# Decoder layer on eight cores: cross heads in 32 adjacent rows, keys stacked by DMAs, plain down products, six experts for both sequences at once, and written orders

**Trace summary.** The page is one execution under the profiler, slowest core; times in us unless marked ns, Lnnn a source line. Parts: engine busy times, 40 slices in busy tenths (PEclk is TensorE's granted clock), DMA queues, the critical chain, the costliest instruction groups (busy, mean ns, idle before and its releaser), DMA issues.

```text
span 261.1 us, 4572 instructions; the slowest of 8 cores (250.5 to 261.1 us)
## 1 busy us (share of the span) xinstructions
PE 235.9 (90%) x1848; PEld 193.6 (74%) x1848; DVE 160.0 (61%) x314; ACT 109.8 (42%) x200; POOL 80.2 (31%) x107
## 2 busy tenths in 40 slices
PE   5996999999999979999998895998999989988992
PEld 3783779776886646687645694995989988888881
DVE  0315343423895955889882286888856987777742
ACT  1061345231136886326568721343544533333310
POOL 8404011113000120042232274652735346443301
PEclk9998589955999999999999998999999999999998
DMA  4699500000006930600000410444500002872000
GB/s 107 159 252 350 170 3 0 3 1 0 0 4 241 363 122 3 228 15 0 4 0 3 187 56 0 147 187 176 216 3 1 3 1 51 295 282 117 0 0 18
DMA packets 9276, 24.58 MB, mean 94 GB/s; under 512 B 1546, under 2 KB 5816, under 8 KB 7848
## 3 DMA queue, kind: packets, MB, share of 16 engines
q1 hardware_dynamic: 8876, 23.91, 26.8%
q10 hardware_dynamic: 380, 0.38, 0.4%
HBM read 24.07 MB, written 0.23 MB: 93 GB/s over the span
## 4 chain that ended last, share of the span: by engine, by line
PE 62%; POOL 10%; ACT 9%; DVE 7%; DMA 5%; issue 4%; SPq 2%; POOLq 0%; ACTq 0%; DVEq 0%
PE psum L1274 27%; PE psum L1627 8%; POOL LOWS L743 7%; PE psum L1475 5%; DMA B<-in_b 5%; PE psum L1500 4%; ACT QS L853 3%; PE psum L1513 3%; PE psum L1283 3%; PE psum L1432 3%; ACT QS L829 2%; PE psum L1288 1%; PE psum L1563 1%; SPq L564 1%; POOL SMX L664 1%
## 5 line engine op out<-in xcount | busy, mean ns | idle before, releaser
L1274 PE MATMUL psum<-TT,FF_RAW 128*128 128x112 f32 x320 | 39.1, 279 | 0.0
L1274 PEld LDWEIGHTS psum<-TT,FF_RAW 128*128 128x128 f32 x320 | 38.1, 195 | 1.0 <-issue 0.7
L1254 DVE TENSOR_TENSOR KHL<-GU,GH 128x448 fp32r<-128x448 f32 x15 | 29.5, 1965 | 10.2 <-ACT GH L870 10.0
L1072 DVE TENSOR_REDUCE MX<-psum 112x1 f32<-112x375 f32 x64 | 31.2, 537 | 3.1 <-PE psum L1475 2.9
L840 ACT ACTIVATE STAGE<-psum 125x448 f32<-125x448 f32 x48 | 24.0, 545 | 8.2 <-PE psum L1500 7.5
L662 POOL TENSOR_TENSOR SM<-SM,EPSV 112x1 f32<-112x1 f32 x10 | 1.9, 192 | 71.8 <-DVE SM L958 60.5
L1274 PE MATMUL psum<-TT,IN_RAW 128*128 128x112 f32 x160 | 21.4, 291 | 1.8 <-DMA IN_RAW<-in_w_qkvT 1.3
L1627 PE MATMUL psum<-QS,GH 128*112 128x256 f32 x60 | 18.4, 307 | 4.8 <-POOL LOWS L743 3.7
L1274 PEld LDWEIGHTS psum<-TT,IN_RAW 128*128 128x128 f32 x160 | 20.3, 205 | 2.5 <-DMA IN_RAW<-in_w_qkvT 1.7
L1475 PE MATMUL psum<-KS,QS 128*112 128x376 f32 x64 | 21.2, 391 | 0.1
L861 ACT ACTIVATE TH<-psum 128x448 f32<-128x448 f32 x16 | 8.7, 542 | 23.9 <-PE psum L1274 23.9
(11 more groups left out here) (211 smaller groups left out, 469.4 us busy)
## 6 DMA issues: line engine op xcount, KB each, us to landing
FF_RAW<-in_w13P SPq DMA_DIRECT2D x6, 1024.0 KB, 4.9
IN_RAW<-in_w13P SPq DMA_DIRECT2D x3, 1024.0 KB, 5.7
LATE_RAW<-in_w13P SPq DMA_DIRECT2D x2, 1024.0 KB, 4.9
PD_RAW<-in_e_w2P SPq DMA_DIRECT2D x3, 512.0 KB, 5.7
KV_RAW<-in_e_w2P SPq DMA_DIRECT2D x3, 512.0 KB, 5.8
CTX_RAW<-in_e_w2P SPq DMA_DIRECT2D x3, 512.0 KB, 6.6
FF_RAW<-in_w1T SPq DMA_DIRECT2D x1, 1024.0 KB, 12.2
FF_RAW<-in_w2T SPq DMA_DIRECT2D x1, 1024.0 KB, 15.9
```

The costliest lines, as they stand in the source:

```text
L1072: dve.tensor_reduce(MX[:, h:h + 1], MB[u][h % 3][0:S, 0:SK], AX, ALU.max, negate=True).then_inc(mx, 1)
L1254: dve.tensor_tensor(GL[q % 2].rearrange("p f q -> p (f q)"), GU[q % 2][:], GH[q % 2][:].rearrange("p f q -> p (f q)").bitcast(F32), ALU.su ...
L1274: ins = pe.matmul(o, l, r, start=(t == 0), stop=(t == len(parts) - 1))
```

**Timings so far.**

- time, median of 3 runs: 258.04 us (256.74 to 263.94)
- the profiled execution's own time: its slowest core, core 6: span 261.1 us (the eight cores: 250.5 to 261.1)
- busy: PE, weight loads, VectorE, ScalarE, GpSimd: 235.9, 193.6, 160.0, 109.8, 80.2 us
- chain that ended last, by engine: PE 62%, POOL 10%, ACT 9%, DVE 7%, DMA 5%
- in it: L1274 (up and other products), L1627 (split down products), POOL LOWS L743 (split of the weights): 27%, 8%, 7%
- granted TensorE clock, 20 to 40, 40 to 60, 60 to 80 us: 0.74, 0.79, 0.87 of full speed
- the same, 160 to 206 and 206 to 252 us: 0.96, 1.00

**Reference program.**

```python
# linear attention block (x: 112 x 256 a sequence)
q_f = elu(q @ proj) + 1; k_f = elu(k @ proj) + 1            # 16 heads, 16 -> 64
attn = (q_f @ (k_f.T @ v)) / (q_f @ sum(k_f))
x1 = layernorm(x + attn @ w_out.T + b_out)
x = layernorm(x + layernorm(x1 + gelu(x1 @ w1.T + b1) @ w2.T + b2))
# cross attention; q1, k1, q2, k2: 16 heads of 8, v: 16 heads of 16, ctx: 375 x 256
attn = softmax(q1 @ k1.T * SCALE) @ v - lam * softmax(q2 @ k2.T * SCALE) @ v
x = layernorm(x + rmsnorm(attn) * subln_w * (1 - LAMBDA_INIT) @ Wp.T + bp)
# causal attention, 16 query heads of 16 on 4 key heads, then the experts
x3 = x + causal(rope(rmsnorm(x) @ wqkv.T)) @ wo.T
h = rmsnorm(x3)
w = top2 of softmax(h @ gate_w.T), normalised                # 112 x 8
for e in range(8):
    g = silu(h @ w1[e].T) * (h @ w3[e].T)                    # 112 x 512
    out += (g @ w2[e].T) * w[:, e:e + 1]
x = layernorm(x + x3 + out)
```

**Change tried.**

- Cross attention: a head's queries and keys take 32 adjacent rows, with the four heads of a group in four row groups. A score product contracts 32 rows; the second round takes four products of 112 columns where one of 448 stood. All four query stacks are made by one group of products and one copy for each half. The maxima are turned by 16 products, and one addition on VectorE puts them into `QS`.
- Keys: 12 DMAs for each sequence write the stacked keys, in place of selection products and copies.
- The projection comes in one DMA and is spread by four ScalarE activations, where eight DMAs stood; the feature products contract 64 rows.
- Causal scores contract 32 rows, four products of 112 columns for one of 448.
- Experts: units instead of turns. Experts 0 and 1 run alone for A, then experts 2 to 7 run for both sequences side by side (224 columns), each as two units of half of the hidden width, then experts 1 and 0 for B. Down products are plain fp32, without any split. Eight expert loads stand where eleven stood.
- The scheduler is gone: the order of each engine is written down.

```diff
...
+Unit = namedtuple("Unit", "expert seqs chunks")
+ALONE = 2
+UNITS = [*[Unit(e, (0,), range(EC)) for e in range(ALONE)],
+         *[Unit(e, (0, 1), range(h * EC // 2, (h + 1) * EC // 2)) for e in range(ALONE, E) for h in range(2)],
+         *[Unit(e, (1,), range(EC)) for e in reversed(range(ALONE))]]
+N_UNITS = len(UNITS)
...
+def loads():
+    held, used, out, of = {}, {}, [], []
+    for v, e in enumerate(VISITS):
+        if e not in held:
+            k = len(held)
+            if k == N_SLOTS:
+                again = {x: next((w for w in range(v, len(VISITS)) if VISITS[w] == x), len(VISITS)) for x in held}
+                gone = max((x for x in held if used[x] < v - 1), key=lambda x: (again[x], -used[x]))
+                k = held.pop(gone)
+                out.append((k, e, used[gone]))
+            else:
+                out.append((k, e, None))
+            held[e] = k
+        used[e] = v
+        of.append((held[e], sum(k == held[e] for k, *_ in out)))
+    return out, of
...
+ADDS = [(q, u, 2 * ((unit.expert - ALONE) % 2) + u if len(unit.seqs) > 1 else q % 2)
+        for q, unit in enumerate(UNITS) if completes(q) for u in unit.seqs]
...
-ORDER, IDLE = timetable(
-    keys_a=named(0, KEYS), keys_b=named(1, KEYS), linear_a=named(0, LINEAR), linear_b=named(1, LINEAR),
...
+TENSOR_ORDER = """
+A.xT A.qk0 B.xT A.qk1 A.qk2 A.qk3 A.v A.kf0 B.qk0 A.qf0 A.ctxT0 B.qk1 A.ctxT1 A.kv0 A.kv1 B.qk2 B.qk3 A.at0 A.at1 A.xk0 A.atT B.v
+A.wo B.kf0 B.qf0 A.x1T A.xk1 A.h0 B.kv0 A.h1 A.h2 A.h3 A.w2_0 A.w2_1 A.w2_2 A.w2_3 B.kv1 A.xv0 A.xv1 A.xv2 B.at0 B.at1 A.x2T
...
+B.h1T A.cpv1 B.cqkv0 B.cqkv1 A.cpvT idle2.2 A.caT A.cwo B.kpT B.qpT B.cs0 B.cs1 A.h2T B.cs2 m0.up0 B.cs3 m0.up1 B.cpT0 m0.up2
+B.cpT1 m0.up3 B.cpT2 B.cpT3 m1.up0 B.cpv0 B.cpv1 m1.up1 B.cpvT m1.up2 B.caT B.cwo m1.up3 m0.down0 m0.down1 B.h2T A.lg B.lg m2.up0
+m2.up1 m1.down0 m1.down1 m3.up2 m3.up3 m2.down0 m2.down1 m4.up0 m4.up1 m3.down0 m3.down1 m5.up2 m5.up3 m4.down0 m4.down1 m6.up0
...
+IDLE = {"idle2.0": 7, "idle2.1": 8, "idle2.2": 5}
...
-                sp.dma_start(PD[HD * r:HD * (r + 1), :, F * r:F * (r + 1)], proj[r]).then_inc(pd_loaded, 16)
+            sp.dma_start(PDC, io["proj"].rearrange("(c r) d f -> (r d) c f", c=2)).then_inc(pd_loaded, 16)
...
+            def stack_keys(u):
+                sp.wait_ge(ones_set, u + 1)
+                for slot, part, done in ((0, KH, s.xk_hi), (2, KH, s.xk_hi), (1, KL, s.xk_lo)):
+                    sp.wait_ge(done, u + 1)
+                    for g in range(G):
+                        sp.dma_start(KS[u][slot:P:G, :, g, :].bitcast(F32), part[rows_of[g]].bitcast(F32)).then_inc(ks_loaded[u], 16)
+            stack_keys(0)
+            stack_keys(1)
...
-                for r in range(4):
-                    yield f"{AB[u]}.ks{r}_sb"
-                    c, g = r // 2, 2 * (r % 2)
-                    if r == 0 and not u:
-                        act.wait_ge(sel_set, SEL_SET)
-                    act.wait_ge(ks_ps, u * 4 + r + 1)
-                    act.activation(KS[u][:, c, g:g + 2, :], KB[u][:, :, 0:SE], ACT.Identity, bias=ONEROW[:, 0:1]
-                                   ).then_inc(ks_sb, 1)
...
-                    for j in range(G):
-                        yield f"{AB[u]}.turned{c}.{j}"
-                        if j == 0:
-                            act.wait_ge(half.mT_ps, n + 1)
-                        ins = act.activation(QS[n % 2][maxrows, :, j, :], MB[u][2][maxrows, 0:G * S].rearrange("p (g q) -> p g q", g=G),
-                                             ACT.Copy, scale=HEADS[maxrows, j:j + 1])
-                    ins.then_inc(half.qm_sb, 1)
+                    yield f"{AB[u]}.stack{c}_sb"
+                    act.wait_ge(qs_ps, n + 1)
+                    act.activation(QS[n][:], MB[u][1 + c][:, 0:G * S].rearrange("p (g q) -> p g q", g=G), ACT.Copy).then_inc(qs_sb, 1)
...
-                def split_weights(q):
-                    yield f"m{q}.whi"
-                    act.wait_ge(slot_loaded[SLOT[q]], expert_loaded(q))
-                    if q >= 2:
-                        act.wait_ge(down_ps, q - 1)
-                    else:
-                        act.wait_ge(half.pv_sb, 4)
-                    act.activation(WH[q % 2], SLOTS[SLOT[q]][1], ACT.Copy).then_inc(w_hi, 1)
-                yield from split_weights(0)
-                for q in range(NB * E):
+                for q in range(N_UNITS):
                     yield f"m{q}.th"
                     act.wait_ge(up_ps, q + 1)
                     if q >= 2:
                         act.wait_ge(hg_sb, q - 1)
                     act.activation(TH[q % 2][:], PM[:, 2 * (q % 2), 0:EC * S], ACT.Tanh, scale=0.5).then_inc(tanh_sb, 1)
-                    if q + 1 < LAST_TURN:
-                        yield from split_weights(q + 1)
-                    if q == LAST_TURN:
-                        break
-                    yield f"m{q}.ghi"
-                    act.wait_ge(g_sb, q + 1)
-                    if q >= 2:
-                        act.wait_ge(down_ps, q - 1)
-                    act.activation(GH[q % 2][:].rearrange("p f q -> p (f q)"), GU[q % 2][:], ACT.Copy).then_inc(g_hi, 1)
...
-                        dve.tensor_tensor(qs[:, g], MB[u][g % 2][:, 0:S].unsqueeze(1).to_broadcast([P, G, S]),
-                                          HEADS[:].unsqueeze(2).to_broadcast([P, G, S]), ALU.mult).then_inc(qs_sb, 1)
...
+                    yield f"{AB[u]}.turned{c}"
+                    dve.wait_ge(half.mT_ps, n + 1)
+                    v = QS[n][:].rearrange("p g q -> p (g q)")
+                    dve.tensor_tensor(v, MB[u][2][:, 0:G * S], v.bitcast(F32), ALU.add).then_inc(half.qm_sb, 1)
...
-                    yield f"{AB[u]}.ks{r}"
-                    if r == 0 and not u:
-                        pe.wait_ge(sel_set, SEL_SET)
-                    if r == 0:
-                        pe.wait_ge(s.xv_sb, n)
-                    else:
-                        pe.wait_ge(ks_sb, u * 4 + r)
-                    for t in range(2):
-                        g = 2 * (r % 2) + t
-                        rows = slice(Q * g, Q * g + Q)
-                        ins = product(KB[u][:, t, 0:SE], [(SK_HI[rows, :], KH[rows, r // 2, :]), (SK_LO[rows, :], KL[rows, r // 2, :])])
-                    ins.then_inc(ks_ps, 1)
...
+                    yield f"{AB[u]}.stack{c}"
+                    if not u and c == 0:
+                        pe.wait_ge(sel_set, SEL_SET)
+                    if c == 0:
+                        pe.wait_ge(s.xq_lo, u + 1)
+                    for g in range(G):
+                        ins = product(MB[u][1 + c][:, g * S:(g + 1) * S], [(SQ_HI[:, g, :], QH[u][:, c, :]), (SQ_LO[:, g, :], QL[u][:, c, :])])
+                    ins.then_inc(qs_ps, 1)
...
-                        pe.matmul(MB[u][h % 3][0:S, 0:SE], qs[:, g, j, :], KS[u][:, c, g, :], start=True, stop=True
+                        pe.matmul(MB[u][h % 3][0:S, 0:SE], QS[n][rows_of[j], g, :], KS[u][rows_of[j], c, g, :], start=True, stop=True
...
-                        ins = pe.transpose(MB[u][2][0:Q, g * S:(g + 1) * S], MHL[:, g * MAXROWS:g * MAXROWS + Q].bitcast(F32),
-                                           ident[0:S, 0:S])
+                    for h in range(H):
+                        g, j = divmod(h, G)
+                        ins = pe.matmul(MB[u][2][rows_of[j], g * S:(g + 1) * S], MHL[:, h, :].bitcast(F32), ident[0:S, 0:S], start=True, stop=True)
...
-                            pe.matmul(banks[k % len(banks)][0:KT, 0:G * S], KS[u][:, c, g, kc * KT:(kc + 1) * KT],
-                                      QS[n % 2][:, g].rearrange("p j q -> p (j q)"), start=True, stop=True).then_inc(st_ps, 1)
+                            for g in range(G):
+                                ins = pe.matmul(banks[k % len(banks)][0:KT, g * S:(g + 1) * S], KS[u][rows_of[j], c, g, kc * KT:(kc + 1) * KT],
+                                                QS[n][rows_of[j], g, :], start=True, stop=True)
+                            ins.then_inc(st_ps, 1)
...
-                    pe.matmul(PS[0:S, 2 * u + t % 2, 0:G * S], QPT[u][:, t, :], KPT[u][:], start=True, stop=True).then_inc(parts[u].cs_ps, 1)
+                    for i in range(GQ):
+                        ins = pe.matmul(PS[0:S, 2 * u + t % 2, i * S:(i + 1) * S], QPT[u][rows_of[t], i, :], KPT[u][rows_of[t], :], start=True,
+                                        stop=True)
+                    ins.then_inc(parts[u].cs_ps, 1)
...
-                    weights = [w[q % 2].rearrange("p (c n) -> p c n", c=EC) for w in (WH, WL)]
+                    unit = UNITS[q]
+                    w2 = SLOTS[UNIT_LOAD[q][0]][1].rearrange("p (c n) -> p c n", c=EC)
+                    g = GU[q % 2].rearrange("p (f u q) -> p f u q", f=len(unit.chunks), u=len(unit.seqs))
+                    steps = [(u, f) for u in range(len(unit.seqs)) for f in range(len(unit.chunks))]
                     for part in range(2):
```

(167 more changed lines are left out.)

350 lines of the change are left out of this document (132 added, 218 removed).

**Effect.** New time over old: 1.1305, so slower.

| | before | after |
|---|---|---|
| time, median | 260.34 us (256.74 to 263.94, 4 runs) | 290.24 us (289.59 to 290.49, 4 runs) |
| ratio | 1 | 1.1305, 95% interval 1.1136 to 1.1473 |
| profiled execution, slowest core | 261.1 us, core 6 | 288.7 us, core 2 |
| busy: PE, VectorE, ScalarE, GpSimd | 235.9, 160.0, 109.8, 80.2 us | 268.5, 120.4, 77.4, 48.3 us |
| mean granted clock of a core | 0.945 to 0.992 | 0.790 to 0.828 |

The account below looks back on a forecast made before the run. It took one long line of TensorE work to set the end: 137 (B's softmax end) + 42 (to B's transpose) + 70 (units) + 7 (tail) = 256 us on the profiled core; 10 off the median gave 248, range 239 to 257.

Parts of the forecast that it names:

- from there to the end (units and tail): From B's transpose for the experts to the kernel's end: 70 us for 14 expert units, then 7 us of tail.
- Ahead of B's last values products: Stretch through B's scores: less VectorE and ScalarE work and fewer small loads end B's softmax 9 us earlier, at 137.
- B's causal stage with two turns beside it: From B's last values products to its expert transpose: 42 us instead of 57, with two turns in between instead of eight.
- The expert units: Behind B's transpose: joint unit 4.95 us, lone one 5.3, against a turn of 5.82; 14 units take 70 us.
- The ten microseconds off the median: Whole kernel: 5 us from the sum, some 5 more from key and projection loads, shorter causal chain and freed VectorE.
- The way to the other side: Narrow score products cancel the saving before B's transpose; TensorE idles in B's causal stage, loses clock: 265 us; slower 0.08.

**Why the prediction was wrong.**

The prediction was 248 us, with 239 to 257 as its range; the kernel took 290.24 us against 260.34, slower by 13% as the ratio of undisturbed runs.

**The main cause.** The change lets every cross and causal score product work on 32 rows of TensorE's array instead of 128, and at that the chip granted half the clock: 0.50 from 82 us on, through most of the scores of both sequences, although TensorE was busy in 20.00 of every 20.00 us from 100 to 160. Before, the clock was 1.00 from 80 to 140 us. With the same instructions over 128 rows in both cross rounds and in the causal scores, the kernel took 255.9 us instead of 290.2 and the clock stood at 1.00 from 80 to 160 us. The reverse shows it as well: the kernel before, with nothing changed but that its cross score products took 32 of their 128 rows, became slower by 7.9% (1.0545 to 1.1034; it took 281.0 us) with the clock at 0.50 from 100 to 120 us. With the two cross rounds over 128 rows and the causal scores left at 32 the kernel took 262.7 us, so the cross rounds account for 27.5 of the 34.3 us and the causal score products for 6.8; in that kernel the clock was 0.67 from 140 to 160 us, in B's causal stage.

The Trainium skill, TensorE: Matmul & The Clock Gate, section "What's actually happening", says that the throttled state is the default and that recent activity releases it. The trace has these two levels, 0.50 and 1.00, but the busy share doesn't tell them apart here: 20.00 of 20.00 us busy went with 0.50 at 32 rows and with 1.00 at 128.

**The terms of the sum**, on the profiled core (values products are those of the exponentials with the values, the last work of B's cross attention on TensorE):

| term | predicted | after | same instructions over 128 rows |
|---|---|---|---|
| start of B's last values products | 137 us | 159.35 | 128.7 |
| from there to B's transpose for the experts | 42 us | 53.2 | 41.6 |
| from there to the end (units and tail) | 77 us | 76.2 | 83.6 |
| sum | 256 us | 288.7 | 253.9 |

- **Ahead of B's last values products.** It was forecast that they would start 9 us earlier, since VectorE and ScalarE lose work, against narrower score products that got no price and a clock of TensorE that was no term. This is the step that failed: they start 14 us later. At half clock TensorE, not VectorE, sets the pace, and the engines that were relieved only waited: the row maxima on VectorE waited 14.8 us for the first-round products between 80 and 130 us. With the clock kept they start at 128.7. That is 17 us under the 145.55 of before, but the core of that 145.55 had itself run at 0.74 to 0.87 of full clock from 20 to 80 us; the four cores of the same execution with 1.00 from 40 to 80 us started them at 133.6 to 134.6, and the eight cores of the kernel over 128 rows at 125.0 to 128.7. So with the clock kept the gain was 5 to 10 us, about the 9 of the forecast.
- **B's causal stage with two turns beside it.** 42 us were forecast. It took 53.2 us, with the clock at 0.67 in the mean from 160 to 200 us, and 41.6 with the clock kept. With only the causal scores at 32 rows it took 51.0. The term was right for a clock of 1.00 and missed by 11 us through the clock.
- **The expert units.** 4.95 us were forecast for a joint unit, 4.76 were measured (3.03 + 1.73). Dropping the split and sharing a weight load between both sequences works as forecast, and from the transpose to the end the kernel took 76.2 us for a forecast of 77.
- **The ten microseconds off the median.** The terms gave 5 us of gain, as 256 against the 261.1 of the profiled core; 5 more were credited to shorter loads, causal chain and a freed VectorE without a row. The 261.1 holds the slow clock of that one core: the four cores that had kept it ended at 250.5 to 251.9. With the clock kept in the score stages the kernel was 0.6% faster than the kernel before (0.9895 to 0.9985), and not by 10 us.
- **The way to the other side** was named as four narrow products for each score stage and TensorE idling in B's uncovered causal stage, at 265 us. The narrow products do cost 7.9 us: with one product of 448 columns for each stage, over 128 rows, the kernel took 248.0 us instead of 255.9. That TensorE would lose its clock was right, but for the wrong reason and in the wrong place: it lost it in the fullest stage, at 82 us, 77 us before B's last values products. Idling in B's causal stage didn't cost it: over 128 rows TensorE was busy in 16.50 of the 20.00 us from 140 to 160, and the clock was 1.00.

The price of the narrow products is measured: over 128 rows 12 of them took 1.25 us, 0.104 each, so 0.42 for the four of a stage against 0.22 for one product of 448 columns. The likely reason, not shown by a run of its own, is that each one needs weights of its own in the same rows as the last. The Trainium skill, TensorE: Matmul & The Clock Gate, section "The mechanism", says that a weight load overlaps a running product only in another row group. The kernel takes three stages, 12 products, one after the other in one row group; these took 2.69 us at half clock, while products in separate row groups started within 0.02 us of each other, which fits, and no run tried another order.

Not settled: how much full-height work it takes to keep the clock, and what score products over 64 rows would have done; no run had them. Between 60 and 80 us 20 first-round products over 32 rows stand among large full-height ones, and the clock was 1.00 there. With only the first round over 128 rows the kernel took 303.6 us, with only the second 302.3, both with the clock at 0.50. These are 12 to 13 us slower than the kernel after. Part of that is the clock of the expert units, 0.81 in many stretches there and 1.00 in the kernel after: from B's transpose to the end the eight cores took 77.0 to 81.5 us with the first round widened and 81.5 to 84.0 with the second, against 76.2. The rest may be lost overlap between row groups: products of 32 rows start within 0.02 us of each other in the kernel after, and 0.59 us apart where one of them takes 128 rows. No run took the two apart.
